# Token-order gathers of expert outputs: GpSimd's loop written out, index columns used in place

**Profiler page.** How to read it: one execution, slowest core, us unless ns; L and a number is a source line. 1 busy time by engine, 2 the same in 40 slices (tenths; PEclk the granted TensorE clock), 3 DMA queues, 4 the chain that set the end, 5 groups by cost and what they waited for, 6 DMA issues and landing times. The chain is left out here.

```text
span 1794.3 us, 29825 instructions
## 1 busy us (share of the span) xinstructions
PE 1024.0 (57%) x8740; PEld 766.9 (43%) x8741; DVE 902.3 (50%) x3104; ACT 460.9 (26%) x1518; POOL 591.4 (33%) x725
## 2 busy tenths in 40 slices
PE   0496739165009999999707223343650399997221
PEld 0264639144006777677605123233550267775111
DVE  3666254354983333333383345535549857775222
ACT  0222315143002222222203101112120078885000
POOL 3231113312004223332007440252001077774774
PEclk9997959687559999999558655566765589998555
DMA  5000012104010000000223121127405044443111
GB/s 159 0 0 1 1 31 58 50 0 94 0 47 10 10 6 6 6 6 6 72 94 90 50 53 52 31 65 229 118 25 96 14 114 133 133 134 91 49 48 58
DMA packets 142752, 100.27 MB, mean 56 GB/s; under 512 B 48976, under 2 KB 129744, under 8 KB 142288
## 3 DMA queue, kind: packets, MB, share of 16 engines
q1 hardware_dynamic: 126544, 66.34, 13.7%
q0 software_dynamic: 16128, 32.99, 6.6%
HBM read 73.08 MB, written 26.21 MB: 55 GB/s over the span
## 5 line engine op out<-in xcount | busy, mean ns | idle before, releaser
L2722 POOL DMA_INDIRECT L_ffn_x_xg<-L_ffn_xn_dram,L_ffn_who x160 | 151.3, 946 | 99.7 <-POOLq L2554 51.2
L1109 POOL DMA_INDIRECT L_ffn_c_og<-L_ffn_o_dram,L_ffn_c_at x160 | 151.8, 949 | 63.9 <-issue 38.6
L2745 PE MATMUL L_ffn_x_p_h<-L_ffn_wgu,L_ffn_x_xgt 128*128 x320 | 101.9, 442 | 0.0
L2849 DVE SCALAR_TENSOR_TENSOR L_ffn_x_hid<-L_ffn_x_sg,L_ffn_x_gate,L_ffn_x_p_h 128x128 f32<-128x128 f32 x160 | 55.5, 347 | 54.1 <-ACT L_ffn_x_sg L2802 52.8
L1138 DVE TENSOR_TENSOR h<-h,L_ffn_c_og 128x128 f32 x96 | 28.2, 294 | 92.3 <-DMA L_ffn_c_og<-L_ffn_o_dram,L_ffn_c_at 92.3
L1721 PE MATMUL a1s_p_q<-a_xt,a_wq 128*128 (+1 forms) x64 | 13.4, 292 | 103.8 <-PEq L1488 103.2
L991 POOL DMA_INDIRECT L_ffn_x_xg<-L_ffn_xn_dram,L_ffn_who x48 | 46.1, 960 | 58.7 <-issue 31.0
L1134 DVE SCALAR_TENSOR_TENSOR h<-L_ffn_c_og,L_ffn_gate,h 128x128 f32 x64 | 22.5, 352 | 82.3 <-DMA L_ffn_c_og<-L_ffn_o_dram,L_ffn_c_at 82.3
L1585 POOL COPY a1s_k<-a_kv 128x128 f32 (+1 forms) x32 | 9.3, 290 | 164.7 <-ACT a1s_qkv L1672 164.6
L2745 PEld LDWEIGHTS L_ffn_x_p_h<-L_ffn_wgu,L_ffn_x_xgt 128*128 128x128 f32 x320 | 55.6, 194 | 13.4 <-issue 0.8
L2797 ACT ACTIVATE L_ffn_x_xgt<-L_ffn_x_p_t 128x128 f32<-128x128 f32 x160 | 31.9, 293 | 94.4 <-PE L_ffn_x_p_t L2738 94.4
(11 more groups left out here) (532 smaller groups left out, 3070.8 us busy)
## 6 DMA issues: line engine op xcount, KB each, us to landing
L_ffn_o_dram<-L_ffn_x_ob SPq DMA_DIRECT2D x104, 128.0 KB, 1.8
L_ffn_wgu<-in_L_ffn_Wg SPq DMA_DIRECT2D x1, 5120.0 KB, 16.7
L_ffn_wgu<-in_L_ffn_Wu SPq DMA_DIRECT2D x1, 5120.0 KB, 31.8
L_ffn_xn_dram<-L_ffn_xn SPq DMA_DIRECT2D x4, 1024.0 KB, 5.5
L_ffn_wd<-in_L_ffn_Wd SPq DMA_DIRECT2D x4, 1024.0 KB, 13.5
L_ffn_x_xg<-L_ffn_xn_dram,L_ffn_who POOLq DMA_INDIRECT x248, 2.7
L_ffn_w2a<-in_L_ffn_W SPq DMA_DIRECT2D x5, 512.0 KB, 11.0
L_ffn_c_og<-L_ffn_o_dram,L_ffn_c_at POOLq DMA_INDIRECT x160, 2.5
```

The source lines that it names most:

```text
L1109: g.indirect_dma_start(out=og[:, u, r, :], out_offset=None, in_=o_dram, in_offset=bass.IndirectOffsetOnAxis(ap=at[:, u, r:r + 1], axis=0)) ...
L2722: g.indirect_dma_start(out=xg[:, t % DEEP, u, :], out_offset=None, in_=xn_dram, in_offset=bass.IndirectOffsetOnAxis(ap=route.who[:, U * t ...
L2745: nc.tensor.matmul(p_h[u][:, 0:2 * H], xgt[:, t % 2, u, :], wgu[:, expert(pe, experts, t, u)].rearrange("c e n -> c (e n)"), start=True, s ...
L2849: nc.vector.scalar_tensor_tensor(out=hid[:, u], in0=sg[:, u, 0:T], scalar=gate[:, t % 2, u:u + 1], in1=p_h[u][:, H:H + T], op0=ALU.mult, o ...
```

**Old kernel.**

| | before |
|---|---|
| time, median of 3 runs | 1796.36 us (1795.95 to 1799.22) |
| profiled execution: time / span | 1796.11 us / 1794.3 us |
| POOL busy | 591.4 us, 33% of the span |
| DVE busy | 902.3 us, 50% |
| PE busy | 1024.0 us, 57% |
| gathers of the combine stages (L1109) | 160, mean 949 ns, 151.8 us busy |
| idle time before L1109 that no engine explains ("issue") | 38.6 us of 63.9 us |
| adds in layers 0 to 2 (L1134) and layer 3 (L1138) | 22.5 us and 28.2 us busy; idle before them, for the gathers' DMA, 82.3 us and 92.3 us |

**Task.**

```python
# layers 0 and 2: 8 experts, 1 per token        layer 1: 32 experts, 2 per token
Eout = jnp.take_along_axis(eo, idx[:, None, None], axis=1)[:, 0, :]
y = G[:, None] * Eout
...
gathered = o[jnp.minimum(dest, N * C - 1)]
y_flat = jax.ops.segment_sum(gathered * w[:, None], token, num_segments=BT)
...
# layer 3: 64 experts, 6 per token, and a shared expert
hw = combine[:, :, None] * h
routed = jnp.einsum('seh,ehc->sc', hw, Wd)
return (shared + routed).reshape(Bx, Tx, Cx)
```

**Modification.** POOL's `Fori` loop becomes a Python loop, so that its program is written out with one instruction for each gather of the whole stage. The index operand of a gather is now the column of `route.dest` itself. The tile `at`, its copy, the semaphores `at_ready` with their waits, and the no-operation behind them are gone. The waits for `used` are against constants, and the first group of each buffer has none, so the two increments ahead of the loop are gone too. VectorE's loop stays as it was.

```diff
@@ -1086,9 +1086,7 @@
     R = n_seq * P
     TURNS = B // (2 * n_seq)
     with Space(nc) as s:
-        at = s.sb(name + "_at", [T, 2, R], i32)
         og = s.sb(name + "_og", [T, 2, R, D])
-        at_ready = [s.sem(f"{name}_at_ready{u}") for u in range(2)]
         used = [s.sem(f"{name}_used{u}") for u in range(2)]
         got = [[s.sem(f"{name}_got{u}_{r}") for r in range(R)] for u in range(2)]
         own = s.sem(name + "_own")
@@ -1097,17 +1095,14 @@
         with nc.Block() as block:
             @block.gpsimd
             def _(g):
-                for u in range(2):
-                    g.sem_inc(used[u], 1)
-                with g.Fori(0, TURNS) as i:
+                for i in range(TURNS):
                     for u in range(2):
-                        g.wait_ge(used[u], i + 1)
-                        g.tensor_copy(at[:, u, :], dest_c[:, bass.ds((2 * i + u) * R, R)]).then_inc(at_ready[u], 1)
-                        g.wait_ge(at_ready[u], i + 1)
-                        g.nop(nofuse=True)
+                        if i:
+                            g.wait_ge(used[u], i)
                         for r in range(R):
+                            n = (2 * i + u) * R + r
                             g.indirect_dma_start(out=og[:, u, r, :], out_offset=None, in_=o_dram,
-                                                 in_offset=bass.IndirectOffsetOnAxis(ap=at[:, u, r:r + 1], axis=0)
+                                                 in_offset=bass.IndirectOffsetOnAxis(ap=dest_c[:, n:n + 1], axis=0)
                                                  ).then_inc(got[u][r], 16)
```

**Predicted.** GpSimd's gather issue was taken to bound the combine stages: 18.2 us from boundaries plus 4.4 us from starts gave 22.6 us, 1796.4 to 1773.8 us, and 1773.5 us with loop set-up. No range was given; the opposite case ended at about 1806 us.

**After the run.** The kernel now needs 1.0% less time.

The kernel after takes 1778.04 us, median of four runs (1776.55 to 1781.27), beside 1797.46 us for the kernel before in the same comparison: a ratio of 0.9898, 95% interval 0.9879 to 0.9918. Of 1797.46 us that is 18.3 us less (14.7 to 21.7); the two medians lie 19.4 us apart, as the ratio is not the quotient of the medians. The forecast was 1773.5 us, 22.9 us less, so the direction and most of the size came, but the forecast saving lies outside the interval.

What follows compares the result with a forecast made beforehand.

Steps and rivals of the forecast that it cites:

- POOL sets the end of a combine stage: Last combine stage: GpSimd's gather issue bounds it; VectorE adds in 0.29 us, then waits, so every microsecond saved counts.
- the loop's set-up: Ahead of the first copy in the combine stages: removing the loop may save about 1 us more.
- the step across a boundary between two groups: Combine stages, POOL: falls from 1.90 to about 1.25 us, 0.65 us at each of 28 inner boundaries, 18.2 us.
- The four starts: Start of each combine stage: first gather comes 1.10 us after the first copy; four give some 4.4 us.
- The stages follow each other behind barriers, so nothing should take this back: Whole kernel: the combine stages' saving, 22.6 us, should reach the total time in full.
- The strongest way to the other side: 160 gathers: written-out program or wide column stride slows each 0.2 us, costing 32 us, about 1806 us; no chance given.

**Why the prediction came out as it did.**

The measured outcome is 18.3 us less (ratio 0.9898, 0.9879 to 0.9918), and 19.4 us less when it was timed again (0.9892, 0.9874 to 0.9910). Its main cause is the copy of the index columns that stood in series with the gathers, once in each of 32 groups: without it the step from the last gather of a group to the first of the next fell from 1.90 to 1.25 us. With the loop kept and one copy ahead of it (which fetches the same number of rows, but the wrong ones) the kernel took 1774.39 us against 1794.04 us; with the program written out and the copies kept it took 1792.88 us against the same 1794.04 us.

- That POOL sets the end of a combine stage, and that VectorE follows every microsecond it saves, held. VectorE's waiting for gathers fell by 22.1 us (174.6 to 152.5), and the four stages became 22.3 us shorter in the trace; 22.6 us were forecast for them, or 22.9 us with the loop's set-up. That the sum came so near is partly luck: the steps between groups gave 1.0 us more than forecast, the starts of the stages 1.3 us less.
- That the step across a boundary between two groups would fall from 1.90 to 1.25 us held to the hundredth: 1647.69 to 1648.94 us. From first gather to last add the stages gave 19.2 us, where 28 boundaries at 0.65 us made 18.2. The rest is small: for one, the first gather after a copy had taken 0.96 us instead of 0.94.
- The four starts were put too high, 4.4 us for the copies, with about 1 us perhaps for the loop's set-up. They gave 3.1 us, 0.73 to 0.89 each, and most of that was the set-up: with the program written out and the copies kept they already gave 2.1 us, which leaves 1.0 us for the copies. The time from the first copy to the first gather, 1.10 us, isn't saved whole: in the last stage the gather now starts 2.58 us after the last store is issued, and the copy used to start 2.37 us after it.
- The step that failed is "The stages follow each other behind barriers, so nothing should take this back". The work between the stages took 4.1 us more in the trace of after, 3.7 us of it between the combine stages of layers 1 and 2. Of that, 2.4 us are 32 products (`a_p_y`) of layer 2's attention: 4.78 us at a granted clock of 0.78 before, 7.19 us at 0.50 after, while VectorE waits. The granted clock rose from 0.5 to 1.0 at 1081.5 us in the trace of before, just ahead of these products; in that of after it stayed at 0.5 (1.2 GHz of 2.4) from 999.8 to 1160.2 us. Another 0.2 us lie in the products just ahead of these, and about 1.0 us in layer 2's expert stage, where the cause was not sought.
- The new program alone doesn't set the time of these products. With a pause (a memset on POOL) of 1.89 us ahead of layer 1's combine the new kernel's products took 4.08 us and the stretch from there to the end of layer 2's experts 133.5 us; with one of 1.07 us the old kernel's took 7.19 us and 136.4 us. What counts is where the work lies beside the moments at which the clock changes: in three of seven traces it rose within 0.8 us of the start of the products, and they took 4.08 to 4.78 us; in the other four it stayed at 0.5, and they took 7.19 us. Those moments are not tied to the kernel's start: the first rise lay between 73.6 and 83.1 us in the seven traces, in which TensorE's first matmul began between 63.4 and 66.2 us. The Trainium skill's page "TensorE: Matmul & The Clock Gate" (Part 1, "What's actually happening") says that the window by which the clock is granted is free-running, not reset by a kernel; the traces agree. For the same reason the two pauses, one execution each, don't show that the shift itself made the difference.
- The strongest way to the other side, that a written-out program or the wide stride of the columns slows each gather by 0.2 us, did not come: the gathers' median is 944 ns before and after, and their pitch 1.25 us.

One thing stays open. In the five traces without a pause, the two kernels with the copies at every boundary (before, and written out with its copies kept) had the short stretch (133.6 and 133.7 us), and the three traces with the fast boundary (after twice, and the loop with one copy) the long one (137.1 to 137.3 us). So most executions of the new kernel may lose these 3.7 us, or five traces may be too few. The times don't decide it: the first interval, 14.7 to 21.7 us, leaves out the 22.3 us of the stages alone, which speaks for a loss in most executions; the second, 16.2 to 22.6 us, holds 18.2 us and 22.3 us. And when it was timed again the traced execution, 1777.06 us, was near the top of six that went down to 1770.78 us.

**What to carry to other kernels.**

On an engine that issues gathers back to back, a tiny copy that prepares the next gather costs its whole hand-over, 0.65 us here for 0.19 us of copying, as soon as that engine sets the stage's end; look for the short instruction followed by an idle gap. The loop's branches and register waits between gathers cost nothing here (steps of 1.25 us with them), so writing out the program was worth little by itself, 2 us of 22, all of it at the starts of the stages. A sum of saved steps is a forecast for the changed stages alone. Where TensorE work further down comes in short pieces at the lower clock, its time can come out some microseconds longer or shorter in the execution that is measured, 4.1 us against 22.3 us here, and the forecast should leave room for that.

**What was not expected of the hardware.**

The same 32 records of `a_p_y` took 4.08, 4.72, 4.78 or 7.19 us in seven traces of kernels that issue them in the same way, and a stretch of 134 us went up or down by 3 to 4 us with them. Old and new kernel, counting their traces with a pause, each had a short and a long one.

Indirect gathers whose index column lies in a table with 6 int32 per token and sequence, 96 per partition, are issued as fast as from a packed tile of 12 columns: 1.25 us from start to start in both. The Trainium skill's page "Perfetto Trace Analysis" (GPSIMD Engine Instruction) advises to time GpSimd by start-to-start spacing and not by reported durations. Here that was the right reading: the copy's reported 0.19 us is less than a third of the 0.65 us that its removal gave.
